# Query projection ahead of key projection, and another order of the first batches' norms, statistics and scores

**Trace summary.** The page is one execution under the profiler, slowest core; times in us unless marked ns, Lnnn a source line. Parts: engine busy times, 40 slices in busy tenths (PEclk is TensorE's granted clock), DMA queues, the critical chain, the costliest instruction groups (busy, mean ns, idle before and its releaser), DMA issues.

```text
span 437.7 us, 8743 instructions
## 1 busy us (share of the span) xinstructions
PE 395.0 (90%) x2330; PEld 288.0 (66%) x2330; DVE 374.1 (85%) x1375; ACT 303.3 (69%) x704; POOL 292.8 (67%) x312
## 2 busy tenths in 40 slices
PE   7789899999999997889899999999989999999830
PEld 7577778888888784456455566677766768655420
DVE  5789999998889999889799887888877898989987
ACT  3578788889999864646677777778677687744300
POOL 4000377777777777777777777777777777766960
PEclk9899999999999999999999999999999999999975
DMA  7991128332222328732776668786768875119996
GB/s 220 311 229 33 43 75 169 77 99 79 81 75 73 101 78 229 229 127 82 219 213 179 201 182 272 264 254 212 255 216 285 272 238 192 56 48 362 371 253 168
DMA packets 61458, 77.94 MB, mean 178 GB/s; under 512 B 8928, under 2 KB 42592, under 8 KB 61408
## 3 DMA queue, kind: packets, MB, share of 16 engines
q1 hardware_dynamic: 52960, 59.92, 47.2%
q0 software_dynamic: 8448, 17.45, 11.5%
HBM read 50.45 MB, written 26.72 MB: 176 GB/s over the span
## 4 chain that ended last, share of the span: by engine, by line
PE 56%; DVE 21%; SPq 7%; issue 6%; ACT 5%; DMA 3%; POOL 0%; DVEq 0%; POOLq 0%; ACTq 0%
PE bank L1156 22%; PE bank L1177 7%; PE bank L1151 6%; PE bank L1016 4%; PE bank L1070 4%; DVE stats L602 3%; PE bank L1101 2%; DMA arena<-wpack 2%; DVE acc L649 2%; SPq L328 2%; PE bank L1132 2%; SPq L329 2%; DVE arena L632 1%; DVE r_idx L676 1%; DVE acc L821 1%
## 5 line engine op out<-in xcount | busy, mean ns | idle before, releaser
L948 POOL DMA_INDIRECT res<-o_sb,ids_of x136 | 134.5, 989 | 41.5 <-issue 41.2
L942 POOL DMA_INDIRECT disp<-ynb_all,slot x96 | 95.2, 992 | 72.8 <-DVE slot L708 44.1
L1156 PE MATMUL bank<-xT,wt 128*128 128x512 f32 x160 | 75.4, 593 | 1.6 <-DMA wt<-wpack 1.6
L1156 PE MATMUL bank<-ynT,shared_w 128*128 128x512 f32 x128 | 58.9, 595 | 0.0
L530 ACT ACTIVATE o_sb<-o_sb,xg_all 128x128 f32<-128x128 f32 x136 | 43.2, 390 | 0.3
L799 DVE SCALAR_TENSOR_TENSOR act<-lin,glu 128x512 f32<-128x512 f32 x50 | 40.1, 801 | 1.6
L1156 PEld LDWEIGHTS bank<-xT,wt 128*128 128x128 f32 x160 | 27.3, 191 | 21.0 <-issue 15.8
L942 POOL DMA_INDIRECT disp<-xg_all,slot x32 | 31.9, 996 | 9.8 <-issue 9.8
L521 ACT ACTIVATE glu<-gate_act 128x512 f32<-128x512 f32 x50 | 31.3, 626 | 7.9 <-DVE gate_act L781 7.8
L1156 PEld LDWEIGHTS bank<-ynT,shared_w 128*128 128x128 f32 x128 | 22.5, 191 | 19.6 <-issue 19.1
L515 ACT ACTIVATE xT<-bank 128x512 f32<-128x512 f32 x34 | 20.3, 598 | 15.4 <-PE bank L1016 14.9
(11 more groups left out here) (219 smaller groups left out, 992.3 us busy)
## 6 DMA issues: line engine op xcount, KB each, us to landing
wt<-wpack SPq DMA_DIRECT2D x20, 386.0 KB, 4.2
arena<-wpack SPq DMA_DIRECT2D x20, 386.0 KB, 4.3
xg_all<-disp SPq DMA_DIRECT2D x25, 260.0 KB, 4.1
ynb_all<-wpack SPq DMA_DIRECT2D x16, 386.0 KB, 4.3
acc<-in_x SPq DMA_DIRECT2D x16, 256.0 KB, 5.4
arena<-res SPq DMA_DIRECT2D x8, 512.0 KB, 5.6
xg_all<-res SPq DMA_DIRECT2D x8, 512.0 KB, 5.9
out<-acc SPq DMA_DIRECT2D x16, 256.0 KB, 3.9
```

The lines of the kernel that those rows point to most:

```text
L942: pool.indirect_dma_start(out=disp, out_offset=bass.IndirectOffsetOnAxis(ap=slot[:, n, k, c:c + 1], axis=0), in_=ynb[b][:, k, c], in_offse ...
L948: pool.indirect_dma_start(out=res, out_offset=bass.IndirectOffsetOnAxis(ap=ids_of[:, j % 16, c:c + 1], axis=0), in_=o_sb[j % NO][:, c], in ...
L1156: pe.matmul(bank[k][:], w[:, k * P:(k + 1) * P], x, start=True, stop=True).then_inc(up_mm, 1)
```

**Old kernel.**

| what | value |
|---|---|
| time, median of 3 runs | 440.65 us (440.14 to 441.0) |
| profiled execution, its own time | 439.47 us |
| its span | 437.7 us |
| TensorE (PE) busy | 395.0 us, 90% |
| VectorE (DVE) busy | 374.1 us, 85% |
| ScalarE (ACT) busy | 303.3 us, 69% |
| GpSimd (POOL) busy | 292.8 us, 67% |
| chain that ended last | PE 56%, DVE 21%, SPq 7%, issue 6%, ACT 5% |

**Reference program.**

```python
x = x + attn(layernorm(x))        # x: 16 x 512 tokens of 128, float32
x = x + ffn(layernorm(x))

# attn: linear attention in chunks of 128 tokens
q = elu(xn @ Wq.T + bq) + 1
k = elu(xn @ Wk.T + bk) + 1
v = xn @ Wv.T + bv
A = where(lower_triangle, q_i @ k_i.T, 0)              # per chunk i
num = A @ v_i + q_i @ kv_sum
den = A.sum(-1) + q_i @ key_sum + 1e-6
out = (num / den) @ Wo.T + bo                          # kv_sum, key_sum: sums of the chunks before
# ffn: softmax router over 8 experts, the best 2 by score + gate_b,
#      swiglu experts weighted by their scores, plus one shared expert
```

**Change tried.** On TensorE each batch's queries are projected ahead of its keys, and only the keys wait for the diagonal of the batch before. ScalarE and VectorE take the queries' features ahead of the keys'. In the start, the first norm comes ahead of the two copies of constants, and these stand apart; the statistics of batch 1 come ahead of the sums for the bias rows, and `rsqrt(1)` and `seed_of(1)` ahead of the loop; 3 dummy matmuls stand where 8 were; the scores of batch 0 come ahead of the transposes of batch 1. From batch 3 on, the first part of the statistics ahead comes behind `route_place`.

```diff
@@ ScalarE
-            def constants():
-                act_e.wait_ge(const_mm, 1)
-                act_e.activation(wov[:], bank[1][:, 0:D], ACT.Copy).then_inc(act_const, 1)
-                act_e.activation(sum_row[:, 0:2 * D], bank[1][0:LO + 1, D:3 * D], ACT.Copy).then_inc(act_const, 1)
...
             def feature_k(n):
                 act_e.wait_ge(k_mm, n + 1)
-                if n > 0:
-                    act_e.wait_ge(qk_ready, 2 * n)
...
             def feature_q(n):
                 act_e.wait_ge(q_mm, n + 1)
+                if n > 0:
+                    act_e.wait_ge(qk_ready, 2 * n)
...
             seed_of(0)
-            constants()
             norm1(0)
+            act_e.wait_ge(const_mm, 1)
+            act_e.activation(sum_row[:, 0:2 * D], bank[1][0:LO + 1, D:3 * D], ACT.Copy).then_inc(act_const, 1)
             to_xnT(0)
+            act_e.activation(wov[:], bank[1][:, 0:D], ACT.Copy).then_inc(act_const, 1)
+            seed_of(1)
             for i in range(NB):
+                feature_q(i)
+                if i >= 1:
+                    seed_of(i + 1)
                 feature_k(i)
-                seed_of(i + 1)
-                feature_q(i)
@@ VectorE
-            dve.wait_ge(act_const, 2)
+            norm_stats(1, 0)
+            norm_stats(1, 1)
+            dve.wait_ge(act_const, 1)
...
-            norm_stats(1, 0)
-            norm_stats(1, 1)
+            rsqrt(1)
...
             for i in range(NB):
-                features_k(i)
-                rsqrt(i + 1)
+                features_q(i)
+                if i >= 1:
+                    rsqrt(i + 1)
                 if i >= 3:
                     route_logits(i - 3)
-                features_q(i)
-                norm_stats(i + 2, 0)
-                if i >= 3:
+                features_k(i)
+                if i < 3:
+                    norm_stats(i + 2, 0)
+                else:
                     route_choice(i - 3)
                 if i >= 1:
                     residual(i - 1)
                 diagonal(i)
                 if i >= 3:
                     route_place(i - 3)
+                    norm_stats(i + 2, 0)
                 norm_stats(i + 2, 1)
@@ TensorE
-            def project_kq(n):
+            def project_qk(n):
                 pe.wait_ge(xnT_ready, n + 1)
+                if n > 0:
+                    pe.wait_ge(q_act, n)
+                pe.matmul(bank[2][:], attn_sb[:, 0], xnT, start=True, stop=True).then_inc(q_mm, 1)
+
+                pe.wait_ge(act_const, 2)
                 if n > 0:
                     pe.wait_ge(diag_ready, n)
                 pe.matmul(bank[1][:], attn_sb[:, 1], xnT, start=True, stop=True).then_inc(k_mm, 1)
-                if n > 0:
-                    pe.wait_ge(q_act, n)
-                pe.matmul(bank[2][:], attn_sb[:, 0], xnT, start=True, stop=True).then_inc(q_mm, 1)
...
             def project_v(n):
                 if n == 0:
-                    pe.wait_ge(act_const, 1)
                     pe.wait_ge(dve_const, 2)
...
-            stay_awake(8)
+            stay_awake(3)
             turn_xn(0)
             for i in range(NB):
-                project_kq(i)
+                project_qk(i)
...
-                if i + 1 < NB:
-                    turn_xn(i + 1)
-                scores(i)
+                if i == 0:
+                    scores(0)
+                    turn_xn(1)
+                else:
+                    if i + 1 < NB:
+                        turn_xn(i + 1)
+                    scores(i)
```

**Effect.** The edit saved 1.1% of the run time.

| | before | after |
|---|---|---|
| time, median | 440.39 us (4 runs, 439.46 to 441.0) | 435.12 us (4 runs, 433.31 to 437.94) |
| ratio | | 0.989, 95% interval 0.9852 to 0.9929 |
| profiled execution, its own time | 439.47 us | 437.94 us |
| its span | 437.7 us | 436.2 us |

The change is worth 5.3 us by the medians, and the forecast of 436.0 us lies 0.9 us from the measured time. The profiled execution happens to be the slowest of the four after the change, 2.8 us above their median, so its end has to be read with care. These are lines of the page after the change (parts 1 and 4).

A forecast was written before the change was run, and what follows sets the result against it. Up to about 80 us a loop through all engines was taken to bound the kernel, then a full TensorE. Prologue 2.2 plus loop 2.4 gave a 4.6 us gain, predicting 436.0 us, between 433.0 and 439.6 us.

The forecast's parts named there:

- The prologue gives 2.2 us: Work before the first batch: norm ahead of constants, about 1.5 us, and scores first, a little more; 2.2 us in all.
- The order in the loop gives 2.4 us over the first seven batches: Query features fill VectorE's waits for key features: about 1.0, then 0.5, then about 0.3 us each over three or four batches.
- TensorE is full from 80 us, so nothing is won there: Later attention batches: TensorE, 9.94 us busy of 10 in one stretch, is the limit, so the change wins only before.
- The statistics moved behind the places are worth almost nothing: In the loop: the moved statistics stay VectorE's work, so moving them is worth almost nothing.
- The lead is carried to the end: After the early batches: the lead should last to the kernel's end, since TensorE is full from there.
- The way to the slower side, a clock that stays low through an early batch,: Early batch: idle TensorE keeps a low clock, matmuls near 8 us nearly double, time 443 us; chance of slower 0.10.

**Why the prediction held in its time and not in all its steps.**

The main cause of the gain is shown: the change is two gains of similar size in the attention stage, and they nearly add. They are read from the start of VectorE's mask on the diagonal in the last batch, batch 15, at 160.37 us in the kernel before. With the start alone changed (first norm ahead of the constants, scores of batch 0 ahead of the transposes of batch 1) it came 3.1 us earlier, with only the queries put ahead of the keys 3.9, and with the whole change 6.6. By medians on one chip, both together with the statistics left in their old place took 433.25 us, the start alone 436.64 and the order of queries and keys alone 435.7. The changed kernel itself measured 435.12 us against 440.39 in one set of runs and 433.19 against 439.38 in another.

- *The prologue gives 2.2 us.* This was the forecast for the work ahead of the first batch. Right, and a little small. The mask of batch 0 began 2.5 us earlier, and the start alone was worth 3.1 by the last batch, since VectorE's wait in batch 1 also shrank by 0.6. The first norm gave 1.5 us as forecast (6.70 against 8.21). The first scores came 3.0 us earlier, but VectorE was then at the statistics and masked them 1.0 us after they were done. A part is the clock: TensorE's granted clock was 0.87 between 11 and 20 us before and 1.00 after, and the first 8 score records took 1.66 us before and 1.16 after. The parts of the start were not run apart, so what each gives by itself is not shown.
- *The order in the loop gives 2.4 us over the first seven batches.* Queries ahead of keys were to fill VectorE's waits up to batch 6. Too large: with the order alone the lead was 1.7 us at batch 6, and beside the new start the order gave 1.3 there (75.22 us with the start alone, 73.90 with start and order). In the changed kernel the lead grew by 2.7 from batch 0 to batch 6, but that holds 0.6 of the start, from the shorter wait in batch 1, and 0.7 of the moved statistics, which was gone by batch 15.
- *TensorE is full from 80 us, so nothing is won there.* Wrong, and the largest error of the argument. The order of queries and keys alone won another 2.2 us behind batch 6. I took 9.94 us busy of 10 as full; but the mask ended at 106.28 us and TensorE loaded the keys' weights at 106.40, so the loop through VectorE still closed once per batch. VectorE's own wait told the same: I read it last at batch 6, 0.31 us, but it stood at 0.57 us in batches 8 and 9 and at 0.49 from batch 10 to 13. With the queries ahead it was gone, and a batch there took 8.73 us instead of 9.08. The Trainium skill, "Perfetto Trace Analysis", section "Per-engine timelines", says that the end of a TensorE instruction in the profile is estimated from a model and not observed. The trace agrees: in the changed kernel a pair of projection matmuls is listed with 1.02 us, and the next pair begins after 0.86.
- *The statistics moved behind the places are worth almost nothing.* This is about VectorE's statistics of batches ahead, moved behind `route_place`. Right: with them put back the mask of batch 15 began at 153.74 us against 153.77.
- *The lead is carried to the end.* Only in part, and not alike in each execution. In one profile of the changed kernel 6.1 us of the lead were left at the last unit of the experts' stage, in another 1.5. In the latter TensorE waited 2.43 and 2.16 us for experts' weights, and the matmuls behind took 3.53 us instead of 1.98 and 5.47 instead of 3.84, as the granted clock was at its low level for a while (its mean from 206 to 212 us was 0.72, from 345 to 350 us 0.71); in the former the waits were 1.86 and 1.11 us and the matmuls ran at the full level. That accounts for 3.2 us of slower matmuls and 1.6 us of longer waits between two executions of one kernel, against 4.6 us between their last units. The Trainium skill, "TensorE: Matmul & The Clock Gate", section "HAM oscillation — how this bites in real kernels", describes such a pattern, with longer waits than these: a wait for a DMA lets the clock fall, and the next matmuls begin slow. The trace agrees by the 5.47 us behind the wait of 2.16 and the 3.84 behind that of 1.11. It was not so behind every wait: in a kernel with 8 stores of pad rows moved back in the sync queue, a wait of 2.30 us was followed by matmuls at the full level, 1.98 us.
- *The way to the slower side, a clock that stays low through an early batch,* did not come: the mean clock between 11 and 20 us rose from 0.87 to 1.00, with five dummy matmuls fewer.

So the forecast of 436.0 us was close by luck, because two errors had opposite signs: 2 us too little in the attention stage, and nothing set aside for what the experts' stage takes back. Where that stage took back little, in the second set of runs, the gain was 6.2 us (433.19 against 439.38) and not the 4.6 of the sum. What decides whether a given execution takes the short or the long waits for weights is left open. Moving the 8 stores of pad rows back behind the weights of tile 8 moved TensorE's wait from tile 5 to tile 9 and brought no gain by the median (434.15 us, where the kernel with only the statistics put back took 433.25 on the same chip); filling two waits with 16 dummy matmuls each cost 3.8 us.

**What to carry to other kernels.**

Where a loop goes through several engines, put the work that does not depend on the loop's last step ahead of the work that does: here it gained both while VectorE waited and while TensorE looked full. Test an engine's fullness at one seam, by what ended just before its next weight load, not by its busy share. A lead won in an early stage should be followed unit by unit to the end and in more than one profile, since later waits can take a different part of it in each execution.

**What the runs showed of the hardware.**

- The low clock behind waits of TensorE: after 2.43 us without work 4 matmul records of 512 columns took 3.53 us, in another run after 2.30 us the same 4 took 1.98 us, at the full level. After 2.16 and 2.35 us 32 records of 128 columns took 5.47 us, after 1.11 us 3.84. The length of the wait alone does not tell it.
- 16 matmuls of 128 by 128 by 128 in float32 are 32 records and took 3.57 us at the full clock, 0.22 us for each matmul.
- One store whose address is read from a table cost the sync queue some 1.3 us: the 8 pad stores took from 193.92 to 203.45 us, and the weights of the next tile stood behind them.
